# Two graph layers on one core: rows laid out as 2 KB per partition, and SyncE's transfers placed in the order of the second stage

### What is the reference?

```python
h = relu(layernorm(x))
# layer 0: per relation r (of 5; the first 4 fill the 128 columns)
x_r = h @ Ws[r] + bs[r]                      # cut to 32 columns each
agg = segment_sum(x_r[src] * (type5 == r), dst)
x1 = x + concat(agg / max(count, 1))
# layer 1: twice, with 8 bases and 16 relations
h = relu(layernorm(x1))
for l in (1, 2):
    m = (h @ W_l)[src, type16]               # W_l[r] = sum_b comp[r, b] * weight[b]
    h = segment_sum(m / count(type16, dst), dst) + h @ root_l + bias_l
    h = leaky_relu(layernorm(h) * g_l + be_l)
out = x1 + h
```

### Which lines change?

An edge group's rows were laid out so that partition p held rows p, 125 + p, 250 + p and 375 + p; a transfer of the group to or from memory consisted of pieces of one row, 512 bytes. Now partition p holds rows 4p to 4p + 3, and a transfer has pieces of 2 KB. Index lists follow: they are loaded by group, and turned by twelve small transposes instead of three. Along the free axis, data that is turned from rows stays in the tiles' order, and what a scan reads is in the edges' order: matmuls between the two write PSUM at a stride of four elements (`in_tiles`), and transposes back to rows read at that stride (`by_edge`). Second, SyncE's stores and loads of the second stage are tokens S0 to S6 of a new `ORDER_A`, which all engines follow.

```diff
-        ORDER_A = steps_in("G0 E0 Z0 X0 Y0 L0 X1 E1 Z1 Z2 Y1 X2 Y2 Z3 G1 Y3 Z4 X3 E2 Y4 E3 Z5 X4 G2 "
-                           "I0 X5 Z6 Y5 X6 I1 G3 E4 Z0' Z1' L5 Z2' Y0' E5 X0' L6 G4 Z3' E6 X1' Y1' G5 X2' "
-                           "Z4' X3' Y2' G6 Y3' Z5' X4' L7 E7 G7 Y4' E8 X5' Y5' Z6' X6'")
+        ORDER_A = steps_in("E0 S1 S0 Z2 X0 G0 Z0 E1 X1 Y0 Z1 L6 Y2 Z3 X3 S2 L5 L0 Y3 Z5 S3 X2 Y1 E3 E2 Z4 S4 X4 S5 I0 "
+                           "X5 G1 Y5 Z0' X6 E4 Y4 Z6 Z2' X0' G2 Y0' E5 Z1' Y1' E6 S4' G4 G3 X2' Y2' Z5' Z3' X1' I1 "
+                           "G5 Z4' S6 X4' G6 E7 X3' Z6' Y4' Y3' E8 Y5' X5' X6' G7 L7")
...
+        def tiles(ap):
+            return ap.rearrange("c (t p) -> c t p", p=P)
+
+        def in_tiles(ap):
+            return ap.rearrange("c (p t) -> c t p", p=P)
...
         def rows_of(t, r0, i):
-            return t[bass.ds(i * GE + r0, GE), :].rearrange("(t p) f -> p t f", p=P)
+            return t[bass.ds(i * GE + r0, GE), :].rearrange("(p t) f -> p t f", p=P)
...
             def pass_a(i, k, q):
-                (last, _, _), (last1, _, _) = steps_a(i, k, q)
-                if type(i) is not int or i < NG - 2:
-                    sp.wait_ge(dve_const, 1)
-                    sp.wait_ge(cont_ready, i + 1)
-                    load_edges(i + 2, q)
-                sp.wait_ge(s_yn, i + 1)
-                sp.dma_start(rows_of(tab2, E, i), ye[:, :, :]).then_inc(st_zs, 16)
-                sp.wait_ge(t_x1[q], k + 1)
-                sp.dma_start(rows_of(x1_dram, 0, i), x1e[:, :, :]).then_inc(st_x1, 16)
-                if not is_last(i):
-                    store_sources(*ahead(i, k, q))
-                store_out(last)
-                sp.wait_ge(t_norm, i + 1)
-                sp.dma_start(rows_of(tab1, 0, i), ne2[:, :, :]).then_inc(st_nt, 16)
-                sp.wait_ge(dve_const, 1)
-                sp.wait_ge(t_h, i + 1)
-                sp.dma_start(grp(own1_dram, i, GE), fo[:, :]).then_inc(st_h, 16)
-                store_out(last1)
+                for kind, j, sub in ORDER_A:
+                    if (kind, j) == ("S", 0) and (type(i) is not int or i < NG - 2):
+                        ...
+                        load_edges(i + 2, q)
+                    elif (kind, j) == ("S", 1):
+                        sp.wait_ge(s_yn, i + 1)
+                        sp.dma_start(rows_of(tab2, E, i), ye[:, :, :]).then_inc(st_zs, 16)
+                    elif (kind, j) == ("S", 2):
+                        sp.wait_ge(t_x1[q], k + 1)
+                        sp.dma_start(rows_of(x1_dram, 0, i), x1e[:, :, :]).then_inc(st_x1, 16)
+                    elif (kind, j) == ("S", 3) and not is_last(i):
+                        store_sources(*ahead(i, k, q))
+                    elif (kind, j) == ("S", 4):
+                        store_out(steps_a(i, k, q)[sub][0])
+                    elif (kind, j) == ("S", 5):
+                        sp.wait_ge(t_norm, i + 1)
+                        sp.dma_start(rows_of(tab1, 0, i), ne2[:, :, :]).then_inc(st_nt, 16)
+                    elif (kind, j) == ("S", 6):
+                        ...
+                        sp.dma_start(grp(own1_dram, i, GE), fo[:, :]).then_inc(st_h, 16)
...
             for m in range(3):
-                t = nc.tensor.transpose(E1[0:P, m * 128:m * 128 + NT], turn[:, m, :],
-                                        ident[0:NT, 0:NT])
+                for j in range(TG):
+                    c = (m * TG + j) * 32
+                    t = nc.tensor.transpose(E1[0:P, c:c + NG], turn[:, m, j:GE:TG], ident[0:NG, 0:NG])
...
-            def turn_back(b, cols):
+            def turn_back(b, cols, by_edge=False):
                 for j in range(TG):
-                    t = nc.tensor.transpose(b[0:P, j * D:(j + 1) * D], cols[:, j * P:(j + 1) * P], ident[:, :])
+                    c = cols[:, j:GE:TG] if by_edge else cols[:, j * P:(j + 1) * P]
+                    t = nc.tensor.transpose(b[0:P, j * D:(j + 1) * D], c, ident[:, :])
...
-                        nc.tensor.matmul(E1[:, 0:GE], wt[:, l, 1 + b, :], scaled[:, b % NS, :],
+                        nc.tensor.matmul(in_tiles(E1[:, 0:GE]), wt[:, l, 1 + b, :], tiles(scaled[:, b % NS, :]),
                                          start=(b == 0), stop=(b == B1 - 1)).then_inc(m_mm, 1)
...
-                    nc.tensor.matmul(E2[:, 0:GE], wt[:, l, 0, :], own[:, q, :], start=True, stop=True
+                    nc.tensor.matmul(in_tiles(E2[:, 0:GE]), wt[:, l, 0, :], tiles(own[:, q, :]), start=True, stop=True
                                      ).then_inc(m_own, 1)
```

More of the change, by code:

```diff
@@ L47 @@
 NX = 4
-SRC_, DST_, OUT_ = 0, 1, 2
 def gnn_kernel(nc, x, src, dst_ext, dst_both, et_both, et5, w0, b0, v1, comp1, root1, bias1, g1, be1,
@@ L101, in gnn_kernel @@
         take = sb("take", [128, 2 + BLK + 2 * B1])
[L104 to L107, removed]
+        raw = sb("raw", [NG, 3, GE], I32)
+        turn = sb("turn", [NG, 3, GE])
+        lastf = sb("lastf", [NG, GE])
         gidx = sb("gidx", [P, NG, 2 * TG], I32)
@@ L193, in gnn_kernel @@
         looked = [sem("looked0"), sem("looked1")]
-        slots_ready, dests_ready = sem("slots_ready"), sem("dests_ready")
+        slots_ready, rows_ready = sem("slots_ready"), sem("rows_ready")
         d_x = [sem(f"d_x{r}") for r in range(NX)]
@@ L277, in grp, with in_edges, edges_of @@
             return ap[:, bass.ds(i * n, n)]
+        def tiles(ap):
+            return ap.rearrange("c (t p) -> c t p", p=P)
+        def in_tiles(ap):
+            return ap.rearrange("c (p t) -> c t p", p=P)
+        def in_edges(ap):
+            return ap.rearrange("c (t p) -> c p t", p=P)
+        def edges_of(ap):
+            return ap.rearrange("c (p t) -> c p t", p=P)
         def rows_of(t, r0, i):
-            return t[bass.ds(i * GE + r0, GE), :].rearrange("(t p) f -> p t f", p=P)
+            return t[bass.ds(i * GE + r0, GE), :].rearrange("(p t) f -> p t f", p=P)
         def dense_rows(t, n):
@@ L357, in _ @@
         def _(sp):
-            sp.dma_start(raw[:, SRC_, :], src.rearrange("(t p) -> t p", p=P)).then_inc(ld_idx, 16)
-            sp.dma_start(raw[:, DST_, :], dst_ext[1:1 + E].rearrange("(t p) -> t p", p=P)).then_inc(ld_idx, 16)
-            sp.dma_start(raw[:, OUT_, :], dst_ext[2:2 + E].rearrange("(t p) -> t p", p=P)).then_inc(ld_idx, 16)
+            for m, t in enumerate((src, dst_ext[1:1 + E], dst_ext[2:2 + E])):
+                sp.dma_start(raw[:, m, :], t.rearrange("(g e) -> g e", e=GE)).then_inc(ld_idx, 16)
             def load_x(n, r):
@@ L426, in pass_a @@
             def pass_a(i, k, q):
-                (last, _, _), (last1, _, _) = steps_a(i, k, q)
-                if type(i) is not int or i < NG - 2:
-                    sp.wait_ge(dve_const, 1)
-                    sp.wait_ge(cont_ready, i + 1)
-                    load_edges(i + 2, q)
-                sp.wait_ge(s_yn, i + 1)
-                sp.dma_start(rows_of(tab2, E, i), ye[:, :, :]).then_inc(st_zs, 16)
-                sp.wait_ge(t_x1[q], k + 1)
-                sp.dma_start(rows_of(x1_dram, 0, i), x1e[:, :, :]).then_inc(st_x1, 16)
-                if not is_last(i):
-                    store_sources(*ahead(i, k, q))
-                store_out(last)
-                sp.wait_ge(t_norm, i + 1)
-                sp.dma_start(rows_of(tab1, 0, i), ne2[:, :, :]).then_inc(st_nt, 16)
-                sp.wait_ge(dve_const, 1)
-                sp.wait_ge(t_h, i + 1)
-                sp.dma_start(grp(own1_dram, i, GE), fo[:, :]).then_inc(st_h, 16)
-                store_out(last1)
+                for kind, j, sub in ORDER_A:
+                    if (kind, j) == ("S", 0) and (type(i) is not int or i < NG - 2):
+                        sp.wait_ge(dve_const, 1)
+                        sp.wait_ge(cont_ready, i + 1)
+                        load_edges(i + 2, q)
[13 more added lines that the diff above has]
+                    elif (kind, j) == ("S", 6):
+                        sp.wait_ge(dve_const, 1)
+                        sp.wait_ge(t_h, i + 1)
+                        sp.dma_start(grp(own1_dram, i, GE), fo[:, :]).then_inc(st_h, 16)
             each_group(sp, pass_a, 3)
@@ L508, in _ @@
             exact = dict(allow_small_or_imprecise_dtypes=True)
-            nc.gpsimd.iota(slotno[:, :], [[P, NT]], base=E, channel_multiplier=1, **exact)
-            nc.gpsimd.iota(tidx[:, :, TG:2 * TG], [[TG * P, NG], [P, TG]], base=0, channel_multiplier=1)
+            nc.gpsimd.iota(slotno[:, :], [[GE, NG], [1, TG]], base=E, channel_multiplier=TG, **exact)
+            nc.gpsimd.iota(tidx[:, :, TG:2 * TG], [[GE, NG], [1, TG]], base=0, channel_multiplier=TG)
             nc.gpsimd.iota(relno[:, :], [[0, 1]], base=0, channel_multiplier=1, **exact)
@@ L566, in next_rows @@
                     pool.wait_ge(row_stored, 64 * (i - 1))
-                pool.wait_ge(dests_ready, 1)
+                pool.wait_ge(rows_ready, 1)
                 nc.gpsimd.tensor_copy(nowrow[:, q, :], column(tidx, i)).then_inc(row_now, 1)
```

(20 more changed lines are left out.)

### Where does the old version spend its time?

How to read it: one execution, slowest core, us unless ns; L and a number is a source line. 1 busy time by engine, 2 the same in 40 slices (tenths; PEclk the granted TensorE clock), 3 DMA queues, 4 the chain that set the end, 5 groups by cost and what they waited for, 6 DMA issues and landing times.

```text
span 1735.7 us, 27295 instructions
## 1 busy us (share of the span) xinstructions
PE 1363.9 (79%) x6282; PEld 850.4 (49%) x6282; DVE 1254.0 (72%) x3418; ACT 947.9 (55%) x3701; POOL 925.4 (53%) x892
## 2 busy tenths in 40 slices
PE   1776776577777777777679999999996888888885
PEld 1665664455556655666535545455452333333332
DVE  5888787788777778777648788787873666656664
ACT  1666664688888888888725555555550111111211
POOL 7554545776666677766143232232303566666664
PEclk9888888688888888888779999999996999989998
DMA  4344444355554445554323233333322122122221
GB/s 107 83 99 103 97 93 100 97 151 152 150 156 140 136 146 154 155 153 155 117 59 96 85 99 87 91 96 88 101 61 65 51 68 67 53 66 66 55 66 40
DMA packets 182961, 173.72 MB, mean 100 GB/s; under 512 B 45477, under 2 KB 150416, under 8 KB 182914
## 3 DMA queue, kind: packets, MB, share of 16 engines
q1 hardware_dynamic: 124034, 116.40, 23.6%
q0 software_dynamic: 46400, 32.22, 8.6%
q10 hardware_dynamic: 12480, 24.58, 3.9%
HBM read 96.00 MB, written 77.05 MB: 100 GB/s over the span
## 4 chain that ended last, share of the span: by engine, by line
PE 43%; DVE 17%; issue 12%; ACT 10%; DMA 7%; SPq 4%; POOL 4%; DVEq 1%; POOLq 0%; ACTq 0%
PE bank L1019 18%; PE bank L878 7%; PE bank L894 5%; PE bank L1022 5%; PE bank L883 4%; DMA et5b<-in_et 3%; DMA gat<-tab,nowidx 3%; ACT sq_d L715 3%; ACT nd L724 2%; POOL out L681 2%; DVE st_d L1127 2%; POOL gat L650 2%; ACT ne L724 2%; ACT fd L736 2%; PE bank L888 1%
## 5 line engine op out<-in xcount | busy, mean ns | idle before, releaser
L1019 PE MATMUL bank<-scaled,wt 128*128 128x500 f32 x800 | 431.7, 633 | 17.2 <-DVE scaled L1353 17.2
L878 PE MATMUL bank<-ident,nd 125*128 125x125 f32 x1200 | 229.6, 328 | 181.7 <-DVE nd L1148 161.8
L532 POOL DMA_INDIRECT gat<-in_x,nowidx x200 | 253.2, 1266 | 131.3 <-DVE x1e L1315 78.7
L1353 DVE TENSOR_TENSOR scaled<-fe,bank 128x500 f32<-128x500 f32 x400 | 259.4, 670 | 77.4 <-PE bank L1022 62.6
L650 POOL DMA_INDIRECT gat<-tab,nowidx x200 | 243.2, 1216 | 91.8 <-issue 47.0
L715 ACT ACTIVATE sq_d<-bank 125x128 bf16<-125x128 f32 x800 | 208.7, 275 | 147.7 <-PE bank L894 138.5
L878 PEld LDWEIGHTS bank<-ident,nd 125*128 125x128 f32 x1200 | 159.6, 167 | 231.6 <-DVE nd L1148 117.5
L724 ACT ACTIVATE nd<-xin,mv_d 125x128 f32<-125x128 f32 x400 | 164.0, 482 | 107.0 <-DVE mv_d L1143 107.0
L1153 DVE SCALAR_TENSOR_TENSOR zd<-fd 128x500 f32<-128x500 f32 x200 | 134.9, 675 | 72.2 <-ACT fd L736 72.1
L681 POOL DMA_INDIRECT out<-x1b,nowout x100 | 122.4, 1224 | 118.4 <-issue 112.1
L736 ACT ACTIVATE fd<-bank,ln 128x500 f32<-128x500 f32 x200 | 151.7, 759 | 57.9 <-PE bank L878 56.5
(11 more groups left out here) (153 smaller groups left out, 2432.4 us busy)
## 6 DMA issues: line engine op xcount, KB each, us to landing
out<-outr SPq DMA_DIRECT2D x100, 250.0 KB
xin<-in_x ACTq DMA_DIRECT2D x96, 250.0 KB
tab<-ne SPq DMA_DIRECT2D x50, 250.0 KB
tab<-ye SPq DMA_DIRECT2D x50, 250.0 KB
own_dram<-fo SPq DMA_DIRECT2D x50, 250.0 KB, 2.1
own<-own_dram SPq DMA_DIRECT2D x50, 250.0 KB, 5.5
dstb<-in_dst_ext SPq DMA_DIRECT2D x25, 250.5 KB, 4.7
et5b<-in_et SPq DMA_DIRECT2D x25, 250.0 KB, 8.7
```

Source lines behind the costliest of these rows:

```text
L532: pool.indirect_dma_start(out=gat[:, q, j, :], out_offset=None, in_=x, in_offset=bass.IndirectOffsetOnAxis(ap=nowidx[:, q, j:j + 1], axis= ...
L878: t = nc.tensor.transpose(b[:, j * P:(j + 1) * P], rows[:, j, :], ident[0:P, 0:P])
L1019: nc.tensor.matmul(E1[:, 0:GE], wt[:, l, 1 + b, :], scaled[:, b % NS, :], start=(b == 0), stop=(b == B1 - 1)).then_inc(m_mm, 1)
L1353: v.tensor_tensor(scaled[:, b % NS, :], fe[:, q, :], coef_bank[b % NQ][:, 0:GE], ALU.mult).then_inc(m_sc, 1)
```

### What were the times without the change?

| | |
|---|---|
| time, median of three runs | 1745.8 us |
| the profiled execution | 1737.53 us, span 1735.7 us |
| TensorE (PE) busy | 1363.9 us (79%) |
| VectorE (DVE) busy | 1254.0 us (72%) |
| ScalarE (ACT) busy | 947.9 us (55%) |
| GpSimd (POOL) busy | 925.4 us (53%) |
| DMA packets | 182961, of them 150416 under 2 KB |
| chain that ended last | PE 43%, DVE 17%, issue 12%, ACT 10%, DMA 7%, SPq 4% |

### What was predicted before the run?

No engine full in the second stage: ScalarE about 19.2 of 22.3 us a pass, part of the room above it SyncE's queue. 1746 - 27 - 1 + 2, about 1720 us; 8 times in 10 between 1690 and 1744 us.

### Did it help?

Change in run time: +1.2%.

The kernel became slower: 1764.87 us against 1740.26 us, medians of 12 runs each, a ratio of 1.0123 with a 95% interval of 1.0095 to 1.0151. The profiled execution has a span of 1762.1 us against 1735.7 us.

What follows compares the result with a forecast made beforehand.

Steps and rivals of the forecast that it cites:

- The step that failed first: Third and fourth stages: no such gain, 0 to 3 us less; start: smaller transposes and wider copies, 2 us more.
- the way to a slower kernel: TensorE's strides: message matmuls' 431.7 us a tenth longer, 43 us back, about 1763 us; slower by over 1%: 0.09.
- taken not to shrink: Third stage: TensorE busy 380.68 of 390 us, its work the same, so shorter row transfers there are off the path.
- The step that failed second: Second stage: shorter SyncE queue time takes a pass from 22.3 to 21.2 us, 1.1 us less, 25 times: 27 us.
- the 10 us a pass that were expected: Second stage: row stores in 125 pieces of 2 KB instead of 500 of 512 bytes free some 10 us of SyncE's queue.
- The store of `fo`: Second stage: held SyncE's queue 5.36 us in the pass shown, counted among row stores of 512-byte pieces.
- The order: Second stage: the new order places each store where its data comes ready; no separate size given.

### Why was the prediction wrong?

The forecast was 1720 us, 26 us less than the 1746 us it started from (27 us from the second stage); the kernel took 1764.87 us, 1.0123 of before, outside the range of 1690 to 1744 us.

**The main cause of the loss is the strided read of the stationary operand on TensorE.** With contiguous reads put back and all else of the change kept, the kernel took 1736.89 us, 1.0008 of before; with the strided reads alone put into the kernel before, 1766.79 us, 1.0140 (both against 1737.5 us for the kernel before on the same chip; neither gives right results, since rows land in wrong places, but their instructions and shapes are those of the kernel that they vary). The stationary operand is the one that a weight load brings in. The transposes that turn the messages (`msg`) back to rows read it at every fourth column and have its load at 320 ns instead of 186 and take 417 ns instead of 298. The third stage, where TensorE is busy for 403 of 409 us, pays this in full: 395.7 us before and with contiguous reads, 407.2 and 407.3 with strided ones, which is 24 passes of four products at 0.12 us each, 11.5 us. The Trainium skill, Advanced Engine Details and Errata, section SBUF Cachelines, states a penalty when every access falls into another 16-byte line. By that rule a float32 read at a stride of four is slowed, and the trace agrees: 186 to 320 ns.

**The step that failed first: the third and fourth stages were to be unmoved (0 to 3 us less), and the start to cost 2 us.** They took 11.5 and 11.7 us more, and the first stage 8.7 us. The start itself, with the small transposes of the index lists, took no longer: the first pass begins at 42.2 us against 42.3. The passes did. The prediction named TensorE's strides as the way to a slower kernel, and its 1763 us met the time within 2 us, but by another mechanism, so that this is luck: it charged a tenth to the message matmuls, which write PSUM at a stride of four. Those took 635 ns against 633 and cost nothing. The Trainium skill, Advanced Engine Details and Errata, section PSUM Cachelines, says that a non-contiguous pattern significantly slows matmuls; the measurement of these writes differs, and it decides. What was missed is the small instruction on the other side, 300 transposes of `agg` and `msg` and 200 products of the counts; the prediction said that some operands are read at a stride, and gave that no price. TensorE's work in the third stage was taken not to shrink, and that it could grow there was priced for the wrong group. It was busy 380.68 of 390 us in the kernel before, so nearly all that is added to its list is added to the stage.

**The step that failed second: a free SyncE queue was to be worth 1.1 us a pass, 27 us.** The queue was freed, and by more than the 10 us a pass that were expected: its time between 355 and 820 us fell from 365 to 77 us, 13.7 us a pass. The second stage still took 530.3 us against 532.5, and 526.6 us with contiguous reads, so layout and order together were worth 2 to 6 us there, from one profile of each. With only the four row stores of that stage cut into 2 KB pieces in the kernel before, the queue was as free (81 us) and the stage 18.7 us longer, while VectorE now waited for loads of x (17.3 us, 1.1 before). A queue that is often taken, and that stands in the chain too, is not a queue whose time comes back: in the kernel before it had 37 us of the second stage on the chain that ended last, and the loads of x 11 us; with the four stores in larger pieces the queue had none and the loads 147 us, and in the changed kernel the loads had 178 us. The loads were the next limit, and the prediction had no term for them.

The store of `fo`, which the prediction counted among those of 512-byte pieces, has pieces of 2000 bytes before and after. It held the queue for 5.36 us where it came behind others; with the four row stores in larger pieces it took 0.36 us.

The two steps weigh alike. From 26 us less to 26.4 us more (by the profiles) are 52 us: 25 in the second stage, 24 in the third and fourth, 7 in the first, less 3 between them.

**The order.** The prediction took it as a small help. With the old layout it is none (1.0032 of before, not clear of noise). With the new layout, the second stage took 530.3 us with the new order and 546.7 us with the old one, 16.4 us that pay back what the layout costs there. Its own price is that VectorE comes early to the loads of x: 39.4 us of waits in the window of the second stage after the change.

**The account**, from the profiles: first stage +8.7 us, second -2.2, third +11.5, fourth +11.7, the rest between them -3.3; 26.4 us together. The third is the strided read. In the first it is 13.7 us of cost against some 5 us that the layout seems to win; but kernels that are alike in that stage differ by as much (231.8 to 237.1 us). The fourth is two things. Its passes alternate between a short and a long one. The twelve short passes, always at a granted clock of 1.00, grew from 164.9 to 170.2 us, and with contiguous reads they took 164.5: that is the strided read. The twelve long ones grew from 209.2 to 215.5 us. A long pass takes 16.9 to 17.9 us at a granted clock of 1.00 and 18.5 to 21.2 us where it fell to 0.75 to 0.91, which it did in 7 or 8 of eleven in the four kernels with the whole layout and in 4 or 5 in the four without it. With contiguous reads in the changed kernel the long passes took 223.3 us, which hides the gain of the short ones. TensorE waits 2.3 to 3.9 us for gathered rows in each of these passes, at a full clock too; why the clock falls in more of them with the layout stays open.

### What carries over to other kernels?

When a layout changes, list each matmul's stationary operand and its stride: a float32 stationary tile read at every fourth column cost 0.12 us a product here, little in one instruction and 24 to 29 us in this kernel. Where data must be reordered, the write of float32 products into PSUM is the place to try first: it was free for the message matmuls here, though no kernel with all of the reordering moved there was run. Before a busy queue is freed, ask what comes next in the chain, and which other transfers it had been keeping out of the way.

### What did the runs show of the hardware?

- A weight load of 128 x 125 float32 took 186 ns contiguous and 320 ns at a stride of four elements, in two kernels each (187 in one); the transpose behind it went from 298 to 417 ns (means). The matmul of 128 x 500 float32 that writes PSUM at a stride of four took 635 ns against 633, the median 583 in both.
- What a store of 250 KB holds SyncE's queue for goes by what is ahead of it as well as by its pieces. In 512-byte pieces the store of `x1e` held it for 4.2 us on average in the second stage before (up to 7.70), but for 0.45 us with the new order alone, where it is issued elsewhere; in 2 KB pieces with the old order for 0.31. The store of `fo`, whose pieces never changed, went from 2.85 to 0.36 us when those ahead of it were cut into larger ones.
- The bytes were not moved faster for it: the DMA engines were busy for 0.49 of the second stage before and 0.50 after, at 146 and 148 GB/s.
- With the same instructions, a long pass of the fourth stage took 17.2 us at a granted clock of 1.00 and up to 20.5 us where it was 0.75 (kernel before).
